# A small stage between two large ones: blocks, early masks and 128-row spread products

### What is the reference?

```python
e = jnp.einsum('ehd,ehd->eh', k[src], q[dst]) / np.sqrt(DK)
m = jax.ops.segment_max(e, dst, num_segments=n)
ex = jnp.exp(e - m[dst])
z = jax.ops.segment_sum(ex, dst, num_segments=n)
a = jax.ops.segment_sum((ex / z[dst])[:, :, None] * v[src], dst, num_segments=n)
...
x = _layernorm(h + a.reshape(n, DM) @ Wo, ln1_g, ln1_b)
f = jax.nn.relu(x @ W1 + b1) @ W2 + b2
```

### What does the change do?

The load and the store of the 840 rows are split into seven blocks, each with a wait of its own. `CT` becomes one tensor, so that one copy takes a block; the small rows (`zT`, `mT`, later the last 16 columns of `orow`) are copied by ScalarE. The masks `same` and `penal` are computed ahead of the wait for the rows. The mask goes into `keep` by a minimum ahead of the exponential instead of a multiplication behind it. `keep`, `take` and `head_of` have 128 rows, of which all but 8 are zero in `keep` and `take`; `take` is computed and spread first. TensorE runs three extra 512-column products at the start and six behind the turning, whose result nobody reads (`keep_clock`). The shift products for `b1` move ahead of the turning back, and the preparation of `wo_high` and `b2` behind the exponentials.

```diff
-            CT = [sb(f"CT{c}", [P, TILES], f32, st) for c in range(4)]
-            zT = sb("zT", [H, TILES], f32, st)
-            mT = sb("mT", [H, TILES], f32, st)
...
-            take = sb("take", [H, TILES], f32, st)
-            zrun = sb("zrun", [H, TILES], f32, st)
-            head_of = sb("head_of", [H, DM], f32, st)
...
+            CT = sb("CT", [P, 4, TILES], f32, st)
+            zT, mT, same, penal, mrun, zrun = (
+                sb(n, [H, TILES], f32, st) for n in ("zT", "mT", "same", "penal", "mrun", "zrun"))
+            keep, take = sb("keep", [P, TILES], f32, st), sb("take", [P, TILES], f32, st)
+            head_of = sb("head_of", [P, DM], f32, st)
+            c_in = [sem(f"c_in{b}") for b in range(BLOCKS)]
...
             with nc.Block() as block:
                 @block.sync
                 def _(sp):
                     first_of = parts[0:TILES * FEW, :].rearrange("(b p r) f -> r p b f", p=BROWS, r=FEW)
-                    sp.dma_start(crow[:, :, :], first_of[0]).then_inc(c_in, 16)
-
+                    for b in range(BLOCKS):
+                        sp.dma_start(crow[:, b, :], first_of[0][:, b, :]).then_inc(c_in[b], 16)
+
+                    sp.dma_start(b2_sb[:, :], b2.unsqueeze(0).to_broadcast([2, DM])).then_inc(b2_in, 16)
+                    sp.dma_start(h1_two[:, :], ln1_b.unsqueeze(0).to_broadcast([2, DM])).then_inc(b2_in, 16)
                     sp.dma_start(wo_sb[:, :, :], Wo.rearrange("(c p) n -> p c n", p=P)).then_inc(wo_in, 16)
                     sp.dma_start(w1_sb[:, :, :], W1.rearrange("(c p) n -> p c n", p=P)).then_inc(w5_in, 16)
                     sp.dma_start(w2_sb[:, :, :], W2.rearrange("(c p) n -> p c n", p=P)).then_inc(w5_in, 16)
                     for n, a in (("g1", ln1_g), ("g2", ln2_g), ("h2", ln2_b)):
                         sp.dma_start(vec[n][:, :], a.unsqueeze(0).to_broadcast([P, DM])).then_inc(w5_in, 16)
-                    sp.dma_start(b2_sb[:, :], b2.unsqueeze(0).to_broadcast([2, DM])).then_inc(b2_in, 16)
-                    sp.dma_start(h1_two[:, :], ln1_b.unsqueeze(0).to_broadcast([2, DM])).then_inc(b2_in, 16)
-                    with nc.allow_non_contiguous_dma(reason="512 shifts, once"):
+                    with nc.allow_non_contiguous_dma(reason="256 biases, 512 shifts, once"):
+                        sp.dma_start(b1_sb[:, :], b1.rearrange("(c p) -> p c", p=P)).then_inc(w5_in, 16)
                         sp.dma_start(h1_col[:, :], ln1_b.rearrange("(c p) -> p c", p=P)).then_inc(w5_in, 16)
+                    by_block = firsts[0:TILES, :].rearrange("(b p) f -> b p f", p=BROWS)
+                    for b in range(BLOCKS):
+                        sp.wait_ge(back_taken, b + 1)
+                        sp.wait_ge(small_taken, b + 1)
+                        sp.dma_start(by_block[b], orow[:, b, :]).then_inc(c_out, 16)
                     sp.wait_ge(w5_in, 7 * 16)
                     sp.wait_ge(wo_in, 16)
                     sp.wait_ge(b2_in, 32)
-                    sp.wait_ge(back_taken, 2 * BLOCKS)
-                    sp.dma_start(firsts[0:TILES, :].rearrange("(b p) f -> p b f", p=BROWS), orow[:, :, :]).then_inc(c_out, 16)
-                    sp.wait_ge(c_out, 16)
+                    sp.wait_ge(c_out, 16 * BLOCKS)
...
-                    chain(g.memset(ones_f[:, :], 1.0))
-                    chain(g.iota(is_rest[:, :], pattern=[[0, 1]], base=0, channel_multiplier=1,
+                    chain(g.memset(take[:, :], 0.0))
+                    chain(g.memset(keep[:, :], 0.0))
+                    g.memset(ones_f[:, :], 1.0).then_inc(ones_ready, 1)
+                    split = Chain(g, b2_ready)
+                    split(g.iota(is_rest[:, :], pattern=[[0, 1]], base=0, channel_multiplier=1,
...
                     g.wait_ge(b2_in, 32)
                     g.tensor_tensor(out=b2_sb[:, :], in0=b2_sb[:, :], in1=h1_two[:, :], op=ALU.add).then_inc(b2_shifted, 1)
                     g.wait_ge(b2_high, 2)
-                    chain(g.tensor_tensor(out=b2_rest[:, :], in0=b2_sb[:, :], in1=b2_top[:, :].bitcast(f32), op=ALU.subtract))
...
                 @block.tensor
                 def _(pe):
-                    pe.wait_ge(c_in, 16)
+                    def keep_clock(n):
+
+                        for _ in range(n):
+                            pe.matmul(bank[6][:, :], ident[:, :], first_dst[:, 0:512], start=True, stop=True)
+
+                    keep_clock(3)
                     for b in range(BLOCKS):
+                        pe.wait_ge(c_in[b], 16)
                         if b >= 2:
-                            pe.wait_ge(c_taken, 6 * (b - 1))
+                            pe.wait_ge(ct_taken, b - 1)
+                            pe.wait_ge(zm_taken, 2 * (b - 1))
+                        pe.transpose(bank[2 + b % 2][0:H, 0:BROWS], crow[:, b, DM:DM + H], ident[0:BROWS, 0:BROWS])
+                        pe.transpose(bank[2 + b % 2][0:H, 256:256 + BROWS], crow[:, b, DM + H:W], ident[0:BROWS, 0:BROWS])
                         for c in range(4):
-                            pe.transpose(bank[b % 2][:, c * BROWS:(c + 1) * BROWS], crow[:, b, c * P:(c + 1) * P],
-                                         ident[0:BROWS, 0:BROWS])
-                        pe.transpose(bank[2 + b % 2][0:H, 0:BROWS], crow[:, b, DM:DM + H], ident[0:BROWS, 0:BROWS])
-                        pe.transpose(bank[2 + b % 2][0:H, 256:256 + BROWS], crow[:, b, DM + H:W],
-                                     ident[0:BROWS, 0:BROWS]).then_inc(c_turned, 1)
-                    pe.wait_ge(head_ready, 3)
-                    pe.wait_ge(c_taken, 6 * BLOCKS)
-                    pe.wait_ge(exp_ready, 3)
+                            last = pe.transpose(bank[b % 2][:, c * BROWS:(c + 1) * BROWS], crow[:, b, c * P:(c + 1) * P],
+                                                ident[0:BROWS, 0:BROWS])
+                        last.then_inc(c_turned, 1)
+                    keep_clock(6)
+                    pe.wait_ge(head_ready, 5)
+                    pe.wait_ge(ct_taken, BLOCKS)
+                    pe.wait_ge(zm_taken, 2 * BLOCKS)
                     for c in range(4):
                         if c >= 2:
                             pe.wait_ge(run_ready, c - 1)
-                        for a, rows in enumerate((keep, take)):
-                            for i in range(2):
-                                last = pe.matmul(bank[4 * (c % 2) + 2 * a + i][:, 0:half], head_of[:, c * P:(c + 1) * P],
-                                                 rows[:, i * half:(i + 1) * half], start=True, stop=True)
-                        last.then_inc(spread4, 1)
-                    pe.wait_ge(run_ready, 5)
+                        if c == 0:
+                            pe.wait_ge(exp_ready, 1)
+                        for i, cols in enumerate(halves):
+                            last = pe.matmul(bank[4 * (c % 2) + 2 + i][:, 0:half], head_of[:, c * P:(c + 1) * P],
+                                             take[:, cols], start=True, stop=True)
+                        last.then_inc(take_spread, 1)
+                        if c == 0:
+                            pe.wait_ge(exp_ready, 2)
+                        for i, cols in enumerate(halves):
+                            last = pe.matmul(bank[4 * (c % 2) + i][:, 0:half], head_of[:, c * P:(c + 1) * P],
+                                             keep[:, cols], start=True, stop=True)
+                        last.then_inc(keep_spread, 1)
+                    pe.wait_ge(w5_in, 7 * 16)
+                    pe.wait_ge(run_ready, 3)
+                    for f in range(2):
+                        for c in range(4):
+                            last = pe.matmul(bank[0][:, f:f + 1], w1_sb[:, c, f * P:(f + 1) * P], h1_col[:, c:c + 1],
+                                             start=c == 0, stop=c == 3)
+                    last.then_inc(shift_done, 1)
+                    pe.wait_ge(run_ready, 4)
                     for b in range(BLOCKS):
                         if b >= 2:
-                            pe.wait_ge(back_taken, 2 * (b - 1))
+                            pe.wait_ge(back_taken, b - 1)
+                            pe.wait_ge(small_taken, b - 1)
                         cols = slice(b * BROWS, (b + 1) * BROWS)
                         for c in range(4):
-                            pe.transpose(bank[b % 2][0:BROWS, c * P:(c + 1) * P], CT[c][:, cols], ident[:, :])
-                        pe.transpose(bank[2 + b % 2][0:BROWS, 0:H], zrun[:, cols], ident[0:H, 0:H])
-                        pe.transpose(bank[2 + b % 2][0:BROWS, H:2 * H], mrun[:, cols], ident[0:H, 0:H]).then_inc(back, 1)
-                    pe.wait_ge(w5_in, 7 * 16)
-                    for f in range(2):
-                        for c in range(4):
-                            last = pe.matmul(bank[4][:, f:f + 1], w1_sb[:, c, f * P:(f + 1) * P], h1_col[:, c:c + 1],
-                                             start=c == 0, stop=c == 3)
```

(134 more changed lines are left out.)

### What did one profiled run look like?

How to read it: one execution, slowest core, us unless ns; L and a number is a source line. 1 busy time by engine, 2 the same in 40 slices (tenths; PEclk the granted TensorE clock), 3 DMA queues, 4 the chain that set the end, 5 groups by cost and what they waited for, 6 DMA issues and landing times. The chain is left out here.

```text
span 2467.1 us, 40189 instructions
## 1 busy us (share of the span) xinstructions
PE 2170.3 (88%) x8124; PEld 1349.0 (55%) x8124; DVE 2152.7 (87%) x3763; ACT 1694.3 (69%) x6204; POOL 1412.6 (57%) x1339
## 2 busy tenths in 40 slices
PE   2999999959998899998999899899999459999995
PEld 1887888734444445444444444444444236666663
DVE  6999777769999999999999999999999348999996
ACT  1333333349999999999999999999999304555554
POOL 2101111077766777667777776667765317878875
PEclk9999999979999999999999999999999759999998
DMA  5545555489999999999999999999998324555552
GB/s 144 187 172 178 188 192 194 180 296 384 382 368 352 364 378 367 373 368 370 365 371 366 360 378 364 350 373 383 362 368 313 85 72 136 160 158 159 159 158 83
DMA packets 250755, 676.15 MB, mean 274 GB/s; under 512 B 37308, under 2 KB 67305, under 8 KB 250627
## 3 DMA queue, kind: packets, MB, share of 16 engines
q0 software_dynamic: 145488, 498.99, 54.7%
q1 hardware_dynamic: 105139, 175.98, 21.2%
HBM read 589.72 MB, written 111.37 MB: 284 GB/s over the span
## 5 line engine op out<-in xcount | busy, mean ns | idle before, releaser
L1035 ACT ACTIVATE wv<-kv,zm 128x64 f32<-128x64 f32 x5040 | 1225.2, 338 | 11.9
L994 POOL DMA_INDIRECT kv<-kv_rows,idx x840 | 885.5, 1054 | 370.3 <-issue 226.6
L1115 PE MATMUL twin<-wv,pick 128*128 128x512 f32 x1260 | 644.0, 620 | 89.0 <-ACT wv L1035 85.0
L1172 DVE TENSOR_TENSOR prod<-kv,twin 128x1024 f32<-128x1024 f32 x420 | 509.6, 1213 | 67.4 <-DMA kv<-kv_rows,idx 56.8
L1188 DVE TENSOR_REDUCE score<-prod 128x16 f32<-128x1024 f32 x420 | 508.7, 1211 | 10.9
L1085 PE MATMUL twin<-q_pair,expand 128*128 128x512 f32 x840 | 402.2, 479 | 31.7 <-DMA q_pair<-q_pairs,idx 24.7
L1115 PEld LDWEIGHTS twin<-wv,pick 128*128 128x128 f32 x1260 | 211.1, 189 | 310.6 <-ACT wv L1035 211.3
L1086 PE MATMUL twin<-q_pair,expand 128*128 128x512 f32 x840 | 334.2, 398 | 0.0
L564 POOL DMA_INDIRECT row_of<-starts_rows,tile_i x49 | 49.1, 1002 | 403.1 <-DVE tile_f L485 403.1
L1085 PEld LDWEIGHTS twin<-q_pair,expand 128*128 128x128 f32 x840 | 160.2, 191 | 143.5 <-issue 124.4
L1115 PE MATMUL twin<-wv_dve_tiles,pick 128*128 128x512 f32 x420 | 215.7, 596 | 0.0
(11 more groups left out here) (246 smaller groups left out, 3548.6 us busy)
## 6 DMA issues: line engine op xcount, KB each, us to landing
parts<-part_sb SPq DMA_DIRECT2D x105, 264.0 KB, 6.1
kv_rows<-kv_out SPq DMA_DIRECT2D x49, 512.0 KB, 2.6
q_pairs<-q_split SPq DMA_DIRECT2D x49, 512.0 KB, 3.8
key_b<-key_rows SPq DMA_DIRECT2D x105, 128.0 KB, 7.7
kv<-kv_rows,idx POOLq DMA_INDIRECT x840, 12.1
xt<-in_x_dram SPq DMA_DIRECT2D x49, 256.0 KB, 3.7
q_rows<-q_out SPq DMA_DIRECT2D x49, 256.0 KB
x_one<-in_x_dram SPq DMA_DIRECT2D x49, 256.0 KB, 2.7
```

The lines of the kernel that those rows point to most:

```text
L994: g.indirect_dma_start(out=kv[a.slot][:, n, :], out_offset=None, in_=kv_rows[:, :], in_offset=bass.IndirectOffsetOnAxis(ap=idx[a.slot][:, ...
L1035: last = act.activation(wv[n][:, cols], kv[b.slot][:, n, DM + h * DK:DM + (h + 1) * DK], ACT.Copy, scale=zm[b.slot][:, n, h:h + 1])
L1115: pe.matmul(SUMS[b.half][:, :], pick[b.half][:, n, :], wv[n][:, :], start=n == 0, stop=n == GT - 1).then_inc(sums_done, 1)
L1172: v.tensor_tensor(out=prod[q % 2][:, :].rearrange("p (t d) -> p t d", t=2), in0=kv[c.slot][:, 2 * q:2 * q + 2, 0:DM], in1=EXPANDED[q % 2][ ...
```

### What were the times without the change?

| what | us |
| --- | --- |
| median of three runs (lowest, highest) | 2466.95 (2463.15, 2468.29) |
| the profiled execution, its span | 2468.85, 2467.1 |
| last store of the edge stage issued | 1928.31 |
| first instruction of this stage (GpSimd) | 1931.62 |
| load of the first rows issued | 1931.98 |
| first multiplication of CT on VectorE | 1970.99 |
| end of the scan of zrun on VectorE | 1992.9 |
| VectorE, one chunk: two multiplications, two scans | 1.22 + 1.03 + 1.09 |
| ScalarE, one exponential of 8x840 | 0.90 |
| GpSimd, the eight subtractions of wo_rest, 1961.14 on | 7.76 |
| load of wo_sb, issue to landing | 13.5 |
| store of firsts, issue to landing | 10.2 |

### Faster or slower?

Change in run time: -1.5%.

The changed kernel took 2427.53 us (four runs, 2422.7 to 2429.52) against 2466.7 us before: a ratio of 0.9845, with a 95% interval of 0.9828 to 0.9861. The profiled execution took 2428.16 us, its span 2426.3.

A forecast was written before the change was run, and what follows sets the result against it. The engines take turns in this stage, so nearly all savings shorten the kernel; at clock 1.00 VectorE is the limit. Savings of 12, 9, 6 to 7, 3 and 5 us, less 1, were summed to about 33: 2434 us, range 2427 to 2446.

The forecast's parts named there:

- a sum of 33 us: Whole stage between edge products and final stage: all savings together, less about 1 us taken back, about 33 us.
- The maximum should start 12 us sooner: Stage start to running maximum: block loads, shared copies and early masks let it start near 1944 instead of 1956.06 us.
- 9 us more up to the first multiplication: Subtraction, exponential and first spread: VectorE's first multiplication near 1950 instead of 1970.99 us, 9 us more saved.
- The clock: Spread products: 128-row operands win 1.00, a chunk's eight instructions take 2.8 instead of 5.6 us; four chunks save 6 to 7.
- The scan of z should end 26 us ahead: End of the z scan, after the four chunks: near 1967 instead of 1992.9 us, 26 us ahead.
- Turning back at 1.00 should save about 3 of 10 us: Turning back after the z scan: at clock 1.00, with small copies on ScalarE, saves about 3 of 10 us.
- The stores by blocks were to leave 6 us behind the last copy: Stage end: block stores leave some 6 us behind the last copy instead of 11.16 us, 5 more saved.
- 1 us was set aside for waits and for GpSimd: Waiting and GpSimd's subtractions, now beside VectorE's multiplications, take perhaps 1 us back.
- a clock that stays at 0.50: Fillers delay the stage, spread stays at 5.6 us: some 20 us left, 2447 us; no separate chance given.
- block transfers that run one behind another at over 3 us each: With the clock case too, 14 transfers run serially, ending near 2473 us: strongest way to slower; slower given 0.01.

### Why the prediction came out right, and where it missed

The main cause of the 39 us (2466.7 to 2427.53) is a stage that shrank from 82.8 to 46.2 us because its transfers, its turning (the transposes on TensorE) and its arithmetic, which had run one behind another, now overlap, and because its products got TensorE's full clock. Undone one at a time from the changed kernel, the parts cost: loads and stores by blocks 15.7 us of the stage, 128-row instead of 8-row spread products 7.3 us, the order around the exponentials 5.0 us, fillers 0.0 us, each read from one profile and known to about half a microsecond. The remaining 8.6 us were not undone one by one and are only read from rows. With one load put back, the time from the first turned row to the maximum was still 7.9 us against 12.4 before, 4.5 less: 2.6 of them are the two masks, which VectorE computed between its last copy and the maximum before and now computes while it would wait for rows:

```profile
1953.53 1.50 DVE L1441 TENSOR_TENSOR same<-first_dst 8x839 f32<-8x839 f32 x1
...
1955.06 0.97 DVE L1443 TENSOR_SCALAR penal<-same 8x840 f32<-8x840 f32 x1
```

The other 1.9 us are the copies and their share of the turning. 2.6 us more came off ahead of the first multiplication, with the old order put back, and 1.4 in the turning back.

The prediction gave 2434 us with 2427 to 2446, from a sum of 33 us. Point by point:

- The maximum should start 12 us sooner after the stage's start: it started 12.6 us sooner (24.44 to 11.81 us). Right. The main reason given, turning that follows the blocks, was shown: one load instead of seven gives 8.05 us of it back, some 1.3 us of which (an estimate from the turning's pace) is the clock that TensorE loses while it waits. The other 4.5 us are the masks and copies above.
- From there 9 us more up to the first multiplication: 8.9. Right. With the old order put back, 6.2 us of this stretch returned (10.4 us from the end of the maximum instead of 4.2).
- The clock: 128-row operands should win 1.00, and the chunks (four groups of 128 columns, each multiplied and scanned by VectorE) 6 to 7 us. They did: 6.1 us, with the granted clock at 1.00 over the whole spread. That the rows do it, and not the fillers, was shown both ways: 8-row products in the changed kernel fell to 0.50 at a busy share of 100%, and 128-row products alone in the kernel before rose to 1.00 and made the spread and scans 6.8 us shorter. The Trainium skill, "TensorE: Matmul & The Clock Gate", section "What's actually happening", says that a hardware block sets the clock by how busy the array has recently been. These runs agree for idle stretches and differ for the 8-row products, whose instructions kept TensorE busy, as the profile counts it, for 12.00 of 12.00 us at 0.50; here the measurement decides.
- The scan of z should end 26 us ahead: it ended 27.6 us ahead. Here the sum was wrong by itself, since 12, 9 and 6 to 7 make 27 to 28 us.
- Turning back at 1.00 should save about 3 of 10 us. This step failed: it saved 1.4, because the clock was at 0.50 again. TensorE did 1.9 us of one-column products and then mostly waited for the scans, and a block still took 1.33 us. The small copies on ScalarE gave nothing here, because TensorE set this pace before as well (busy for 10.00 of 10.00 us, below); what came off is that the first block of CT is now turned during the scan of z (in the changed kernel at 1959.79, while the scan ends at 1961.69) and not behind it. With five fillers in those gaps the clock stayed at 1.00 and a block took 0.79 us, but the stage gained only 1.8 us, in part because the fillers themselves held up zrun's turning back. From the kernel before:

```profile
1993.00:2003.00 10.00, 10.00 (x46) 7.47 (x46) 5.21 (x13) 0.00 (x0) 0.00 (x0) 0.50 0.00 0
```

```profile
1994.41 0.69 DVE L1472 COPY orow<-twin 120x512 f32<-120x512 f32 x1 [1.50 <-PE twin L1409]
...
1995.75 0.69 DVE L1472 COPY orow<-twin 120x512 f32<-120x512 f32 x1 [0.56 <-PE twin L1409]
```

- The stores by blocks were to leave 6 us behind the last copy, 5 saved. They left 3.7 and saved 7.6: the right mechanism with the term mis-sized by 2.6 us. With turning back at 1.33 us a block, the transfers kept up, and only the last one was left. The Trainium skill, "Perfetto Trace Analysis", section "DMA Optimizations", says that splitting transfers may let some start sooner, and that the whole may end sooner where the DMA engines are mostly idle. The trace agrees: in the kernel before the DMA engines' share was 0.00 throughout the turning back, and with one store put back in the changed kernel the tail was 11.3 us.
- 1 us was set aside for waits and for GpSimd beside VectorE's multiplications. It did not come: two multiplications took 1.19 to 1.22 us, as before.
- Of the dangers named, a clock that stays at 0.50 and block transfers that run one behind another at over 3 us each, neither came. The seven loads were issued within 3.1 us and landed a median of 4.6 us behind their issue, so they overlapped.

Inside the stage the forecast was thus 3.6 us short (33 against 36.6): 1.6 at the scan of z, 2.6 at the stores and 1 for the waits, less the 1.6 that the turning back failed to give. That the last one hid part of the others is luck. The other 2.6 us between 36.6 and the measured 39.2 come from outside the stage and from scatter between executions: this stage started up to 5.8 us apart in profiles whose code ahead of it is the same. The later and larger sets of runs of the kernel before, at 2464.4 and 2464.3 us, would put the gain at 36.9 and 36.8 us, near the stage's 36.6; they were taken in other sessions than those of the changed kernel. The measured 2427.53 us lies only 0.5 us inside the stated range, so the range held by little.

### What carries over to other kernels?

A short stage in which every engine waits for the last one pays for each serial link, so cut it along the time axis and write down each link's length; here blocks of 120 rows turned a wait of 12.0 us for the rows and a tail of 11.3 us behind the last copy into 5.3 and 3.7 us. Look at the granted clock beside TensorE's busy share: a product over 8 rows can be busy all the time at half the clock, and padding it with zero rows cost two GpSimd memsets of 0.80 us, off the critical path, and bought 7 us. Filler products deserve a run without them before they are kept, since here nine of them bought nothing where they stood, and five more between the scans and the turning back shortened the stage by 1.8 us in a single profile.

### What was not expected of the hardware?

- Products with 128 rows, of which 120 hold zeros in the moving operand, ran at a granted clock of 1.00; the same products with 8 rows lost it behind a stretch at 1.00 and did not win it in the kernel before, where TensorE was busy 22.7 of 23.0 us at 0.50:

```profile
1965.00:1988.00 23.00, 22.68 (x32) 10.37 (x32) 11.47 (x14) 0.00 (x0) 3.90 (x5) 0.50 0.00 1
```

- The turning back, four products of 128 columns with 128 rows between small ones with 8 rows and 8 columns, was busy 8.1 of 9.0 us at 0.50 and did not win the clock. Started at 1.00, behind fillers, it ran at 1.00 to its end, the last 5 us of it without a filler in between.
- With the old order the clock was lost in the 3.0 us for which TensorE waited behind the fillers: 0.88 on average from 1946 to 1949 and 0.55 from 1949 to 1952. A wait on the chain of exponentials thus cost twice, once itself and once in the 3.14 us of the first four instructions, which take 1.57 at 1.00.
